# Raw float32 operands in the one-tile expert branch of an attention and mixture-of-experts kernel

## What was changed

The one-tile branch is now `arm_one`. It multiplies the raw float32 weights by a float32 copy of one tile of inputs (`xs_one`, made by ScalarE for every expert) and by the gelu outputs themselves, which have four places (`hid`). ScalarE and VectorE still split all weights, inputs and activations. Raw weight buffers are loaded again only when the outputs of their chunk are done (`y_chunk`), in every branch; the load of chunk 4 of expert 0 stands behind the load of the tokens.

```diff
                     hold(sp, w1_lo, CH * e + c - 3)
                     hold(sp, w2_lo, CH * e + c - 3)
+                    hold(sp, y_chunk, CH * e + c - 3)
...
             load_bias(0)
-            load_chunk(0, 4)
             hold(sp, numbered, 16 + 16 * NT * B)
             load_tokens(0)
+            load_chunk(0, 4)
...
                     act.wait_ge(h_out, FT * e + NF * (c - 1))
+                    act.wait_ge(w1_lo, CH * e + c - 1)
...
                     act.wait_ge(y_chunk, CH * e + c - 1)
+                    act.wait_ge(w2_lo, CH * e + c - 1)
...
                     act.wait_ge(xs_turned, KC * e + k + 1)
+                    nc.scalar.copy(xs_one[:, k, :], ps_h[:, k, 0:TP]).then_inc(xs_kept, 1)
...
-                if not (isinstance(e, int) and e == 0 and f < 2):
-                    act.wait_ge(h_lo, FT * e + f - 1)
-                nc.scalar.activation(hid[:, f % 2, :], ps_h[:, f % 4, 0:CAP], ACT.Gelu,
+                if not (isinstance(e, int) and e == 0 and f < 4):
+                    act.wait_ge(h_lo, FT * e + f - 3)
+                    act.wait_ge(y_chunk, CH * e + f // 2 - 1)
+                nc.scalar.activation(hid[:, f % 4, :], ps_h[:, f % 4, 0:CAP], ACT.Gelu,
...
+            def hidden_whole(e, c, later=0, passed=0):
+                loaded(e, c, w1_in, passed)
+                pe.wait_ge(xs_kept, KC * (e + 1))
+                for m in range(NF):
+                    f = NF * c + m
+                    if c < 2:
+                        pe.wait_ge(xs_lo, KC * (e + 1))
+                    else:
+                        pe.wait_ge(gelu_done, FT * e + f - 3 + NF * later)
+                    for k in range(KC):
+                        last = mm(ps_h[:, f % 4, 0:TP], w1_raw[:, c % 4, k, m * P:(m + 1) * P], xs_one[:, k, :],
+                                  start=(k == 0), stop=(k == KC - 1))
+                    last.then_inc(h_out, 1)
+
+            def outputs_whole(e, c, parts=range(NF), later=0, passed=0):
+                if 0 in parts:
+                    loaded(e, c, w2_in, passed)
+                for m in parts:
+                    f = NF * c + m
+                    pe.wait_ge(gelu_done, FT * e + f + 1 + NF * later)
...
+                    last = mm(ps_y[0:TP, 0, :], hid[:, f % 4, 0:TP], w2_raw[:, c % 4, m, :],
+                              start=(f == 0), stop=(f == FT - 1), skip_group_check=True)
+                if NF - 1 in parts:
+                    last.then_inc(y_chunk, 1)
...
+            def arm_one(e, last):
+                hidden_whole(e, 1)
+                outputs_whole(e, 0)
+                for c in range(1, CH - 1):
+                    hidden_whole(e, c + 1)
+                    outputs_whole(e, c)
+                if not last:
+                    turn_slots(e + 1)
+                outputs_whole(e, CH - 1)
+                if not last:
+                    hidden(e + 1, 0)
+                turn_outputs(e, 1)
...
-                    arm(e, 1, last)
+                    arm_one(e, last)
```

More of the change, by code:

```diff
@@ L193, in whole @@
         xs_in = over(ctx, "xs_in", [TP, NST, D])
-        hid = over(ctx, "hid", [P, 2, CAP])
-        gap(ctx, "gap_v", NS * D - NST * D - 2 * CAP)
+        gap(ctx, "gap_v", NS * D - NST * D)
         hid_hl = over(ctx, "hid_hl", [P, 4, 2, CAP], F32R)
@@ L200, in whole @@
         b2_sb = over(ctx, "b2_sb", [TP, 1, D])
-        gap(ctx, "gap_k", 8 * S - (2 * NST + 1) * D)
+        xs_one = over(ctx, "xs_one", [P, KC, TP])
+        gap(ctx, "gap_k", 8 * S - (2 * NST + 1) * D - KC * TP)
         y_sb = over(ctx, "y_sb", [TP, NST, D])
+        hid = over(ctx, "hid", [P, 4, CAP])
         cst_in, router_in = sem("cst_in"), sem("router_in")
@@ L244, in whole @@
         b1_scaled = sem("b1_scaled")
-        xs_turned, xs_hi, xs_lo = sem("xs_turned"), sem("xs_hi"), sem("xs_lo")
+        xs_turned, xs_hi, xs_lo, xs_kept = sem("xs_turned"), sem("xs_hi"), sem("xs_lo"), sem("xs_kept")
         w1_hi, w1_lo, w2_hi, w2_lo = sem("w1_hi"), sem("w1_lo"), sem("w2_hi"), sem("w2_lo")
@@ L1001, in split_hidden @@
                     dve.wait_ge(y_chunk, CH * e + f // 2 - 1)
-                v.tensor_copy(hid_hl[:, f % 4, 0, :], hid[:, f % 2, :]).then_inc(h_hi, 1)
+                v.tensor_copy(hid_hl[:, f % 4, 0, :], hid[:, f % 4, :]).then_inc(h_hi, 1)
                 dve.wait_ge(h_hi, FT * e + f + 1)
-                less(hid_hl[:, f % 4, 1, :], hid[:, f % 2, :], hid_hl[:, f % 4, 0, :]).then_inc(h_lo, 1)
+                less(hid_hl[:, f % 4, 1, :], hid[:, f % 4, :], hid_hl[:, f % 4, 0, :]).then_inc(h_lo, 1)
             def results(e):
@@ L1307, in turn_slots, with loaded @@
                     last.then_inc(xs_turned, 1)
+            def loaded(e, c, w_in, passed):
+                pe.wait_ge(w_in[c % 4], 16 * (2 * e + c // 4 + 1 + passed))
+            def hidden_whole(e, c, later=0, passed=0):
[17 more added lines that the diff above has]
+                    pe.wait_ge(gelu_done, FT * e + f + 1 + NF * later)
+                    if f == 0:
+                        pe.wait_ge(y_ready, NST * e + 1)
+                    if f == FT - 1:
+                        pe.wait_ge(y_kept, KC * e)
+                    last = mm(ps_y[0:TP, 0, :], hid[:, f % 4, 0:TP], w2_raw[:, c % 4, m, :],
+                              start=(f == 0), stop=(f == FT - 1), skip_group_check=True)
+                if NF - 1 in parts:
+                    last.then_inc(y_chunk, 1)
             def hidden(e, c, tiles=NST, later=0):
@@ L1353, in turn_outputs @@
                 pe.wait_ge(y_kept, KC * (e + 1))
+                if tiles == 1:
+                    mm(ps_y[0:TP, 1, 0:E], low16[:], hot16[:, 0, :], start=True, stop=True,
+                       skip_group_check=True).then_inc(y_turned, 1)
+                    return
                 for i in range(tiles):
```

## The program it belongs to

```python
x = x + xattn(layernorm(x), ctx, ctx, Wq, Wk, Wv, Wo)
# ffn(layernorm(x)):
routes = argmax(softmax(xf @ W_sw + b_sw)); capacity = T // E     # 3584 // 8 = 448
buf[routes, pos] = xf                                             # [E, 448, 512]
h = gelu(einsum('ecd,edf->ecf', buf, W1) + b1)                    # F = 2048
expert_out = einsum('ecf,efd->ecd', h, W2) + b2
final = where(kept, expert_out[routes, pos], xf)
```

## Where the time went without the edit

| what | before |
| --- | --- |
| time, median of 3 runs | 1749.75 us (1747.21 to 1755.1) |
| profiled execution: time, span | 1750.9 us, 1749.2 us |
| TensorE matmul busy | 1658.9 us, 95% |
| VectorE, ScalarE, GpSimd busy | 43%, 44%, 17% |
| share of the chain that ended last | PE 90%, DVE 4% |
| float32r hidden products on 112 columns | 504 records, 70.1 us busy |
| float32r output products of 112 rows by 512 | 144 records, 45.3 us busy |
| granted TensorE clock, 1700 to 1710 us | 0.50 |
| granted TensorE clock, 1200 to 1210 us | 0.63 |
| granted TensorE clock, 1650 to 1660 us | 1.00 |

### One profiled run, no edit

The page is one execution under the profiler, slowest core; times in us unless marked ns, Lnnn a source line. Parts: engine busy times, 40 slices in busy tenths (PEclk is TensorE's granted clock), DMA queues, the critical chain, the costliest instruction groups (busy, mean ns, idle before and its releaser), DMA issues.

```text
span 1749.2 us, 33369 instructions
## 1 busy us (share of the span) xinstructions
PE 1658.9 (95%) x11884; PEld 1437.1 (82%) x11885; DVE 759.6 (43%) x1576; ACT 771.5 (44%) x1135; POOL 301.8 (17%) x310
## 2 busy tenths in 40 slices
PE   7999999999999999999999999829899999989986
PEld 6888888888888888888888888618798999989875
DVE  5224334334243343342433433247644466545685
ACT  3634634536346345363463453515433344333553
POOL 0001111011011110110111101122404041322243
PEclk9999999999999999999999999867999999999987
DMA  8546465474564654645646545624534354433351
GB/s 233 126 127 142 119 147 132 126 166 109 135 147 112 143 144 116 168 108 132 161 99 141 146 116 129 187 75 132 166 121 130 119 161 147 159 114 123 116 217 33
DMA packets 102293, 237.17 MB, mean 136 GB/s; under 512 B 28923, under 2 KB 31243, under 8 KB 102112
## 3 DMA queue, kind: packets, MB, share of 16 engines
q1 hardware_dynamic: 89408, 208.52, 44.0%
q0 software_dynamic: 12832, 27.88, 6.7%
HBM read 127.38 MB, written 22.05 MB: 85 GB/s over the span
## 4 chain that ended last, share of the span: by engine, by line
PE 90%; DVE 4%; issue 2%; DMA 1%; SPq 1%; ACT 1%; POOL 0%; DVEq 0%; ACTq 0%; POOLq 0%
PE ps_four L1100 15%; PE ps_four L1075 15%; PE ps_four L1322 14%; PE ps_scores L1344 12%; PE ps_scores L1135 11%; PE ps_four L1153 9%; PE ps_four L1110 5%; PE ps_four L1118 5%; DVE w_hl L736 2%; PE ps_four L1164 2%; PE ps_four L1124 1%; DVE hid_hl L1002 1%; PE ps_four L1306 1%; PE ps_scores L1356 0%; DVE y_sb L1013 0%
## 5 line engine op out<-in xcount | busy, mean ns | idle before, releaser
L599 ACT ACTIVATE probs<-ps_scores 125x896 f32<-125x896 f32 x384 | 347.6, 919 | 146.6 <-PE ps_scores L1135 145.6
L1322 PE MATMUL ps_four<-xs_hl,w_hl 128*128 128x448 f32 (+2 forms) x1536 | 286.6, 346 | 23.5 <-DVE w_hl L736 11.3
L1322 PEld LDWEIGHTS ps_four<-xs_hl,w_hl 128*128 128x128 f32 x1536 | 264.5, 203 | 44.3 <-issue 21.6
L1075 PE MATMUL ps_four<-ctx_hl,wk_hl 128*128 128x376 f32 x1488 | 300.2, 338 | 0.0
L1100 PE MATMUL ps_four<-wv_hl,ctx_hl 128*125 128x512 f32 x1152 | 272.5, 394 | 0.0
L1100 PEld LDWEIGHTS ps_four<-wv_hl,ctx_hl 128*125 128x125 f32 x1152 | 213.1, 185 | 52.8
L1075 PEld LDWEIGHTS ps_four<-ctx_hl,wk_hl 128*128 128x128 f32 x1488 | 246.9, 189 | 6.8 <-issue 5.4
L1135 PEld LDWEIGHTS ps_scores<-q_st,k_st 96*125 96x125 f32 x1536 | 205.1, 190 | 48.3 <-issue 35.0
L1135 PE MATMUL ps_scores<-q_st,k_st 96*125 96x224 f32 x1536 | 236.4, 282 | 5.1 <-DMA k_st<-kq_hl 4.4
L736 DVE TENSOR_TENSOR w_hl<-w_raw,w_hl 128x1024 fp32r<-128x1024 f32 x128 | 161.9, 1305 | 126.1 <-ACT w_hl L669 125.4
L736 DVE TENSOR_TENSOR kq_hl<-ps_four,kq_hl 128x375 fp32r<-128x375 f32 x128 | 69.9, 548 | 334.1 <-ACT kq_hl L577 334.1
(11 more groups left out here) (133 smaller groups left out, 1481.3 us busy)
## 6 DMA issues: line engine op xcount, KB each, us to landing
k_st<-kq_hl SPq DMA_DIRECT2D x768, 93.8 KB, 2.1
w_raw<-w SPq DMA_DIRECT2D x128, 512.0 KB, 4.4
q_st<-kq_hl SPq DMA_DIRECT2D x192, 112.0 KB
ctx_raw<-ctx_t SPq DMA_DIRECT2D x32, 375.0 KB, 4.6
x_in<-x SPq DMA_DIRECT2D x16, 448.0 KB, 3.7
x_res<-x SPq DMA_DIRECT2D x16, 448.0 KB, 4.2
xrows<-rows POOLq DMA_DIRECT2D x16, 448.0 KB, 3.6
out<-xn POOLq DMA_DIRECT2D x16, 448.0 KB, 8.8
```

What stands on the lines that cost most here:

```text
L599: nc.scalar.activation(probs[0:SP, i % PB].rearrange("p (a h) l -> p a (h l)", a=2), ps_s[0:SP, i % 2, :, 0:2 * L], ACT.Sigmoid).then_inc( ...
L1075: last = mm(bank[:, 0:HALF + 1], w_hl["k"][:, a, k, g * P:(g + 1) * P], ctx_hl[:, c, k, h * (HALF - 1):h * (HALF - 1) + HALF + 1], start=( ...
L1322: last = mm(ps_h[:, f % 4, 0:n_slots], w1_hl[:, c % 2, a, k, m * P:(m + 1) * P], xs_hl[:, d, k, 0:n_slots], start=(k == 0 and n == 0), sto ...
```

## Forecast, written ahead of the run

VectorE's splits were taken to hold undisturbed chunks at 4.2 us; gains of 5 to 6 (last expert), 2 to 3 (first) and 1 us (end), less 1 for copies, were summed as 8 to 9: 1741 us, 8 in 10 within 1731 to 1752.

## Measured

Change in run time: -0.63%.

The kernel after takes 1738.43 us, the median of 8 runs (1735.85 to 1740.44). The kernel before, in runs beside it, takes 1749.38 us (8 runs, 1741.57 to 1757.72). The ratio is 0.9937, with a 95% interval of 0.9913 to 0.9961: faster by 0.6%, or 11.0 us. The kernel before spreads over 16 us in these runs, the kernel after over 4.6. In 29 more runs of the kernel before, beside the first experiments, those up to 1745 us had a mean granted clock of 0.969 to 0.971, and those above 1755 us one of 0.959 to 0.964.

What follows compares the result with a forecast made beforehand.

Steps and rivals of the forecast that it cites:

- The price of a raw product: One-tile branch, TensorE: hidden chunk 1.85 us, two output calls of 0.85 to 1.0 us each; chunk from 4.2 to about 3.7 us.
- VectorE paces the undisturbed chunks: One-tile branch: VectorE still makes every split, so an undisturbed chunk stays at 4.2 us; seventh expert gains nothing or 1 us.
- The last expert: Last expert: no TensorE waits for splits, fewer lower-clock chunks, each about 7 us instead of near 7.7; gain 5 to 6 us.
- 1 us at the end: End of the kernel: outputs no longer wait for the last split, a gain of 1 us.
- The first expert: First expert: TensorE no longer waits for late splits, with fewer chunks at the lower clock; gain 2 to 3 us.
- nothing from the later weight loads: Raw weight loads, now issued later: no cost, as they have over two chunks to land.
- The input copies: Copies of the inputs on ScalarE: a cost of 1 us.
- The rival to the other side, half a microsecond idle in each chunk at the lower clock: VectorE-paced stretches: some ten more chunks at 7 us for 4.2, about 1768 us; slower by over 0.5% given 0.11.

## Looking back

### Why the kernel became faster, and where the prediction was right or wrong

The main cause: in the one-tile branch TensorE no longer waits for VectorE's splits of weights and activations, and so VectorE is never left without work in the last expert. VectorE's own work there is 35 us, before and after. Before, it stood idle for 11.7 us more. TensorE had waited 2.35 us and 3.19 us for it, each time came back at a granted clock of 0.50, and passed the delay on through ScalarE. After, VectorE's idle time is nil, and the last expert takes 35.2 us in place of 47.5.

Two kernels separate the waits from the cheaper products, by the last expert in one trace of each. With the raw products padded to 4.16 us a chunk, nearly as dear as the old 4.2, and no waits, the last expert took 35.2 us. So once the waits are gone, the cheaper products add nothing there. With the cheap raw products and the waits put back it took 41.4 us, and the kernel 1747.3 us, not clearly faster than before. In that trace the first wait cost VectorE 0.6 us in place of 6.1, as the lower clock lasted some 4 us and not 17. The second cost 5.5 us, as before. A third kernel, the one before with its first wait filled by extra products, took 42.2 us in the last expert, with the full clock kept up to the second wait; its median shows no clear gain. VectorE's own work stayed at 34 to 35 us in all of them (34.1 us, with some 15 us of idle time, with the old products and all else of the change). What changed was its idle time.

- **The price of a raw product: right, and a little high.** I had read from twelve float32 calls in the attention that one call leaves two records, and expected 1.85 us for a hidden chunk, 0.85 to 1.0 us for an output call, and 3.7 us a chunk. It measured 1.77, 0.86 and 3.49 us. The Trainium skill ("FP8 and Floating Point Precision", "TensorE Precision Notes") counts four passes through the array for true FP32. The trace agrees for the output call: four times 512 columns in 0.86 us are 2.4 columns a nanosecond, one for each cycle of the full clock. The hidden call took 0.22 us for four times 112 columns, 2.0 a nanosecond.
- **VectorE paces the undisturbed chunks: right.** I expected nothing to 1 us from the seventh expert. It gained 0.3 us in the two traces, and took 1.2 us less in the kernel after than in one with the raw products in the last expert alone.
- **The last expert: the mechanism right, the size half of what it was.** I expected TensorE to stop waiting for late splits and to run at the lower clock less often, for 5 to 6 us there and 1 us at the end, 6 to 7 in all. It was 12.3 us, 8.7 of them in VectorE's idle times inside the chunks and 3.0 in the one ahead of its results. I had priced a disturbed chunk at 7 us, still at the lower clock. But in the kernel after the granted clock was 1.00 from 1692 to 1717 us, and no chunk but the last was disturbed at all.
- **The first expert: wrong.** I expected 2 to 3 us of gain. It took 59.4 us in the trace, against 57.7 and 56.7 us in two traces with the old code in that expert. Two steps failed. The first is that TensorE's lead is used up at the end of a branch, where the next inputs come from VectorE. It waited 3.84 us there, at first came back at a granted clock of 0.50, and took 7.48 us for the next 24 products in place of 5.12. These 2.4 us are more than the whole loss. With the waits for the splits put back, TensorE waited only 1.00 us there, the 24 products took 5.12 us, and the first expert 57.0 us. The second step is "nothing from the later weight loads". It missed that the next expert's token load stands behind the held weight loads in the same queue. It left at 1201.8 us in place of 1181.0, and so GpSimd's addition of 4.5 us fell on a busy VectorE. With the token load put early, the first expert took 56.9 us, and the kernel 1737.0 us, which is not clearly less than 1738.4. The weights did not all land in time either. In the seventh expert TensorE waited 2.16 us for one load and then took 3.63 us for 16 products in place of 1.93; VectorE lost nothing by that. One trace is thin ground for sizes here: two kernels with the same code in the first expert took 57.5 and 60.2 us, with 7.71 and 10.06 us for the first 48 products, at granted clocks of 1.00 and 0.50.
- **The input copies: too dear.** I charged 1 us. From the first transpose to the first product of the first expert it is 4.62 us before and 4.77 after, and experts 2 to 6, which have the copies too, took 406.5 and 406.2 us.
- **The rival to the other side, half a microsecond idle in each chunk at the lower clock: did not come.** TensorE does not idle a little in each chunk. In the last expert it runs seven chunks back to back and idles at the end. In the seventh it idles twice, for 2.16 and 4.39 us, and ran slowly only just behind: 3.63 us for 16 hidden products in place of 1.93, and 2.92 us for 16 transposes in place of 1.70.

I gave the sum as 8 to 9 us. The terms as listed make 7 to 9 us, or up to 10 with the seventh expert. 11.0 us were measured, within the range, and in part by luck: too little for the last expert and too much for the first partly made up for each other.

How GpSimd holds VectorE up is a rule in the Trainium skill: "SBUF — State Buffer", section "SBUF: two separate sides", says that the pair of ports shared by the two is an exclusive lock for the whole instruction, also for a VectorE instruction with two inputs in SBUF against a GpSimd one that reads SBUF. The trace agrees in length: the subtraction of 0.63 us took 5.56 us beside the addition of 4.52. Which of the two took hold first it does not settle, as the subtraction is recorded 0.55 us ahead of the addition.

### What to carry to other kernels

When two engines are both nearly full and wait for each other in each step, look for the one whose work the change leaves as it is, here VectorE with 35 us, and count its idle time. Here that, and not the work saved on the other engine, was what the change could win. A product that reads raw operands can be worth it although its own time hardly falls, because it takes a wait out of the loop. When a load is given a new wait, look at everything behind it in its queue, and at what that will later collide with.

### What the runs showed that I had not expected

How long the lower clock lasted differed a great deal after waits of about the same length. In the kernel before, TensorE waited 2.35 us and then worked without a gap on float32r products of 112 columns; windows of its trace on TensorE alone (us, busy and count, clock, DMA share, GB/s):

```profile
1695.40:1700.00 4.60, 4.60 (x22) 0.51 0.71 246
1700.00:1705.00 5.00, 5.00 (x20) 0.50 0.48 186
1705.00:1710.00 5.00, 5.00 (x21) 0.50 0.68 195
1710.00:1712.00 2.00, 2.00 (x9) 0.50 0.37 124
1712.00:1715.00 3.00, 3.00 (x22) 0.91 0.01 3
...
1722.00:1726.00 4.00, 4.00 (x16) 0.50 0.00 0
1726.00:1729.00 3.00, 3.00 (x27) 0.97 0.00 0
```

That is 17 us at the lower of the two levels, 1.2 GHz. After its second wait, of 3.19 us to 1719 us, the same kernel was back at 2.4 GHz after some 7 us (the last two rows), with the same products. With the raw products and the old waits it waited 2.23 us and was back at 2.4 GHz after some 4 us:

```profile
1697.80:1700.00 2.20, 2.20 (x13) 0.63 0.94 371
1700.00:1702.00 2.00, 2.00 (x7) 0.56 0.07 15
1702.00:1704.00 2.00, 2.00 (x13) 1.00 0.02 0
```

In all three, TensorE is busy by the records the whole time. What makes the difference is open: the kernel before has both 17 and 7 us with one kind of product, and no run changed the kind alone.

The other surprise is the idle time of TensorE at the start of a branch, with nothing that the profile shows to wait for. It changed with code elsewhere in the program: 4.58 us for the second expert before, 4.45 after, 5.87 with extra products in the last expert of the kernel before, 8.25 with the old products and all else of the change, and 21.2 us more in three places with three more calls in each hidden chunk. It can hide or feign a gain as large as this one. A short edit is therefore judged by its own stretch of the trace as well as by the kernel's time, and by more than one trace: with the same code, the first expert took 57.5 us in one and 60.2 in another.
